# One core: additions of an expert sum without empty places, six row buffers, full-height fourth down product, contexts unrolled with three weight slots

**Profiler page.** The page is one execution under the profiler, slowest core; times in us unless marked ns, Lnnn a source line. Parts: engine busy times, 40 slices in busy tenths (PEclk is TensorE's granted clock), DMA queues, the critical chain, the costliest instruction groups (busy, mean ns, idle before and its releaser), DMA issues. The chain is left out here.

```text
span 1976.4 us, 37423 instructions
## 1 busy us (share of the span) xinstructions
PE 1656.6 (84%) x12199; PEld 1026.9 (52%) x12199; DVE 1224.9 (62%) x2716; ACT 1061.9 (54%) x2656; POOL 640.1 (32%) x480
## 2 busy tenths in 40 slices
PE   3778999999999878998896678562599999999993
PEld 2555756646656544554554445442355555555551
DVE  3656796797787886687696666767433333333332
ACT  1336855846747636566574766531644444444441
POOL 2442503404405300000000213212166666666661
PEclk9679999999999978999998989675599999999996
DMA  6650030120120248767775000114178878887877
GB/s 185 215 196 1 27 97 14 33 86 12 49 73 17 66 159 278 249 221 249 253 245 193 1 18 24 30 40 124 41 136 180 199 163 182 171 170 164 170 123 233
DMA packets 139819, 251.29 MB, mean 127 GB/s; under 512 B 26038, under 2 KB 77494, under 8 KB 139266
## 3 DMA queue, kind: packets, MB, share of 16 engines
q1 hardware_dynamic: 110306, 203.82, 32.3%
q0 software_dynamic: 29344, 45.29, 14.1%
HBM read 175.00 MB, written 99.61 MB: 139 GB/s over the span
## 5 line engine op out<-in xcount | busy, mean ns | idle before, releaser
L2623 PE MATMUL g_ps<-ring,xT 128*128 x1572 | 300.3, 327 | 0.7 <-issue 0.5
L992 POOL TENSOR_TENSOR pr<-pr,sm 100x1444 f32<-100x1444 f32 x64 | 166.2, 2597 | 361.7 <-DVE sm L1024 361.7
L2572 POOL DMA_INDIRECT acc<-rows,slot_rows x131 | 208.5, 1592 | 141.3 <-ACT rows L2705 85.4
L2645 PE MATMUL d_ps<-ring,hT 128*128 (+1 forms) x655 | 190.4, 383 | 8.1 <-ACT hT L2691 8.0
L2729 DVE SCALAR_TENSOR_TENSOR hf<-sg,g_ps 128x192 f32<-128x192 f32 x131 | 46.4, 354 | 241.5 <-ACT sg L2678 241.5
L2623 PEld LDWEIGHTS g_ps<-ring,xT 128*128 128x128 f16 x1572 | 142.1, 98 | 71.6 <-issue 5.8
L2562 POOL DMA_INDIRECT xg<-xtab,slot_sources x131 | 137.6, 1050 | 86.8 <-issue 75.9
L1019 DVE TENSOR_REDUCE sm<-s_banks 100x2 f32<-100x722 f32 x128 | 115.8, 905 | 76.1 <-PE s_banks L763 75.6
L916 ACT ACTIVATE pr<-s_banks,sm 100x361 f32<-100x361 f32 x256 | 142.1, 567 | 34.2 <-DVE sm L1019 30.1
L763 PE MATMUL s_banks<-kvp,qp 128*100 128x361 f16 x768 | 138.6, 317 | 9.1 <-ACT pr L916 4.7
L820 PE MATMUL o_bank<-cT,N_hi 128*128 128x400 f16 x512 | 129.4, 335 | 0.0
(11 more groups left out here) (323 smaller groups left out, 3901.5 us busy)
## 6 DMA issues: line engine op xcount, KB each, us to landing
split_f<-in_gu SPq DMA_DIRECT2D x64, 384.0 KB, 4.1
split_gu<-split_o SPq DMA_DIRECT2D x64, 384.0 KB, 2.9
ring<-split_gu SPq DMA_DIRECT2D x32, 768.0 KB, 5.7
head<-in_head SPq DMA_DIRECT2D x16, 864.0 KB, 5.5
tern_w<-in_tern SPq DMA_DIRECT2D x48, 256.0 KB, 3.0
split_f<-in_down SPq DMA_DIRECT2D x32, 384.0 KB, 4.0
split_d<-split_o SPq DMA_DIRECT2D x32, 384.0 KB, 3.4
ring<-split_d SPq DMA_DIRECT2D x32, 256.0 KB, 6.4
```

Source lines behind the costliest of these rows:

```text
L992: nc.gpsimd.tensor_tensor(pr[:, s % 3], pr[:, s % 3], small[:, s % 3, 2, :].unsqueeze(2).to_broadcast([SEQ, 4, KEYS]), ALU.mult).then_inc( ...
L2572: nc.gpsimd.indirect_dma_start(out=core.acc[i % NACC][:, :], out_offset=bass.IndirectOffsetOnAxis(ap=core.slots[:, i:i + 1], axis=0), in_= ...
L2623: last = nc.tensor.matmul(g_ps[i % 2][:, 0:2 * INTER], xT[:, i % 2, a * KT + k, :], ring(i, (2 * k + w) * 2 * INTER, 2 * INTER), start=((k ...
L2645: last = nc.tensor.matmul(d_ps[i % 2][:, :], hT[0:parts, i % 2, pair, :], ring(i, D + col * DIM, DIM, parts), start=(n == 0), stop=(n == 4))
```

**Timings so far.**

| what | value |
|---|---|
| three runs | 1974.25, 1982.61, 1984.58 us |
| profiled execution | 1978.22 us, its span 1976.4 us |
| ScalarE's first context copy | starts at 35.40 us |
| ScalarE's high part of N for heads 0, 4, 8, 12 | starts at 36.42, 62.34, 91.89, 119.36 us |
| first load of the next stage (`kvp`) is issued | at 143.2 us |
| share of the DMA engines at 40 to 50, 50 to 60, 70 to 80 us | 0.84, 0.91, 0.90 |
| TensorE from 1600 to 1700 us | 100.00 us busy, granted clock 1.00, DMA share 0.84 |
| start of a tile's down products | 1621.71, 1625.56, 1629.42 us |
| first and last down product | 1431.6 and 1943.1 us |

**Reference program.**

```python
x = x + L0_xattn(layernorm(x), ctx, ...)      # kv_rope = ctx * cos + rotate_half(ctx) * sin; 16 heads
x = x + L0_ffn(layernorm(x), ...)             # ternary weights
x = x + L1_xattn(layernorm(x), ctx, ...)
x = x + L1_ffn(layernorm(x), ...)
# L1_ffn, T = 1600 tokens, 32 experts of 192, at most 8 of them per token:
topv, topi = top_k(softmax(x @ gate.T), 8)
active = topv / topv.sum() * alpha >= 0.05    # at least the best one stays
combine[t, topi] = routing_weights            # zero where not active, rows sum to 1
for e in range(32):
    acc += (silu(x @ g_e.T) * (x @ u_e.T)) @ d_e.T * combine[:, e]
```

**Change tried.** In `prepare` the loops over batches are unrolled. The head weights get a third slot; a context is loaded before, not after, the one two earlier is stored; the rows of x come in four loads spread over the stage instead of two at its start, and `kr` in the middle instead of the start. Each engine takes the head weights' product before the context. In the experts the list of additions is now that of the gather, whose empty places lie outside the bounds and are skipped; the spare rows go. The weighed rows have six buffers instead of three. The fourth down product uses 128 rows instead of 64, over ring rows that are set to zero in the routing stage. The sum that the last tile does not use is read back first, after its own additions. Left out below: declarations, index changes that follow from the loops, and the routing list's names.

```diff
@@ -356,30 +357,38 @@
...
-                def load_head(h, p):
-                    sp.wait_ge(n_sum.sem, n_sum.room(h))
-                    sp.wait_ge(c_sum.sem, c_sum.room(h))
-                    sp.dma_start(head[:, p], w["head"][h]).then_inc(w_in[p].sem, 16)
+                def load_head(h):
+                    if h >= NH:
+                        sp.wait_ge(n_sum.sem, n_sum.after(h - NH))
+                        sp.wait_ge(c_sum.sem, c_sum.after(h - NH))
+                    sp.dma_start(head[:, h % NH], w["head"][h]).then_inc(w_in[h % NH].sem, 16)
+
+                def load_rows(c):
+                    arrived = (x_even, x_odd)[c % 2]
+                    if c >= 2:
+                        sp.wait_ge(arrived, 16 * (c // 2))
+                    sp.dma_start(core.x_rows[:, c * CB:(c + 1) * CB, :],
+                                 w["x"][c * CB:(c + 1) * CB].rearrange("b s d -> s b d")).then_inc(arrived, 16)
 
                 saved.start(sp)
                 load_context(0, 0)
                 sp.dma_start(cos[:, :, :], w["cos"]).then_inc(tab_in, 16)
                 sp.dma_start(sin[:, :, :], w["sin"]).then_inc(tab_in, 16)
-                sp.dma_start(core.x_rows[:, 0:CB, :], w["x"][0:CB].rearrange("b s d -> s b d")).then_inc(x_first, 16)
-                load_head(0, 0)
+                load_head(0)
+                load_rows(0)
                 load_context(1, 1)
-                load_head(1, 1)
-                sp.dma_start(core.x_rows[:, CB:BATCH, :], w["x"][CB:BATCH].rearrange("b s d -> s b d")
-                             ).then_inc(x_rest, 16)
-                sp.dma_start(kr[:, :, :], w["krT"]).then_inc(kr_in, 16)
-                with sp.Fori(0, BATCH // 2 - 1) as i:
-                    for p in range(2):
-                        b = i * 2 + p
-                        save_context(b, p)
-                        load_context(b + 2, p)
-                        load_head(b + 2, p)
-                save_context(BATCH - 2, 0)
-                save_context(BATCH - 1, 1)
+                load_head(1)
+                load_head(2)
+                for b in range(BATCH):
+                    if b + 2 < BATCH:
+                        load_context(b + 2, b % 2)
+                    save_context(b, b % 2)
+                    if b + NH < BATCH:
+                        load_head(b + NH)
+                    if b % CB == 0 and b // CB + 1 < NCH:
+                        load_rows(b // CB + 1)
+                    if b == BATCH // 2:
+                        sp.dma_start(kr[:, :, :], w["krT"]).then_inc(kr_in, 16)
                 for p in range(2):
                     sp.wait_ge(saved[p].sem, saved[p].after(BATCH // 2 - 1))
 
@@ -390,7 +399,7 @@
...
                 half = DC // 2
-                with pool.Fori(0, BATCH // 2) as i:
...
                     ring.start(pe)
                 ln.start_pe(pe)
                 pe.wait_ge(core.made, IDENT_MADE)
-                with pe.Fori(0, BATCH // 2) as i:
-                    for p in range(2):
-                        n = i * 2 + p
-                        turn_latent(i, n, p)
-                        turn_keys(n, p)
-                        inner(i, n, p)
-                        ln.turn(pe, n, p)
-                        outer(n, p)
+                for n in range(BATCH):
+                    p = n % 2
+                    inner(n, p)
+                    turn_latent(n // 2, n, p)
+                    ln.turn(pe, n, p)
+                    turn_keys(n, p)
+                    outer(n, p)
 
@@ -475,21 +485,18 @@
                                          ).then_inc(f_hi.sem, 1)
 
                 ln.root(act, 0)
-                act.wait_ge(kr_in, 16)
-                nc.scalar.activation(core.kr_hi[:, :, :], kr[:, :, :], ACT.Copy, scale=KR_SCALE).then_inc(kr_hi, 1)
-
-                def chunk(c):
-                    for bi in range(CB):
-                        n, p = c * CB + bi, bi % 2
-                        context_hi(c * (CB // 2) + bi // 2, n, p)
-                        inner_hi(n, p)
-                        ln.high(act, n, p)
-                        outer_hi(n, p)
-
-                with act.Fori(0, NCH - 1) as c:
-                    chunk(c)
-                    ln.root(act, c + 1)
-                chunk(NCH - 1)
+                for n in range(BATCH):
+                    p = n % 2
+                    inner_hi(n, p)
+                    ln.high(act, n, p)
+                    if n % CB == CB - 1 and n + 1 < BATCH:
+                        ln.root(act, n // CB + 1)
+                    context_hi(n // 2, n, p)
+                    outer_hi(n, p)
+                    if n == BATCH - CB - 1:
+                        act.wait_ge(kr_in, 16)
+                        nc.scalar.activation(core.kr_hi[:, :, :], kr[:, :, :], ACT.Copy, scale=KR_SCALE
+                                             ).then_inc(kr_hi, 1)
 
@@ -517,29 +524,28 @@
...
-                dve.wait_ge(x_first, 16)
+                dve.wait_ge(x_even, 16)
                 ln.statistics(dve, 0)
-                dve.wait_ge(kr_hi, 1)
-                nc.vector.scalar_tensor_tensor(core.kr_lo[:, :, :], kr[:, :, :], KR_SCALE, core.kr_hi[:, :, :],
-                                               ALU.mult, ALU.subtract)
-
-                def chunk(c, more):
-                    for bi in range(CB):
-                        n, p = c * CB + bi, bi % 2
-                        ln.norm(dve, n, p, bi)
-                        context_lo(n, p)
-                        inner_lo(n, p)
-                        ln.low(dve, n, p)
-                        outer_lo(n, p)
-                        if more:
-                            dve.wait_ge(x_rest, 16)
-                            ln.moments(dve, n + CB, bi)
-                    if more:
+                ln.norm(dve, 0, 0, 0)
+                for n in range(BATCH):
+                    c, bi, p = n // CB, n % CB, n % 2
+                    inner_lo(n, p)
+                    ln.low(dve, n, p)
+                    if bi < CB - 1:
+                        ln.norm(dve, n + 1, 1 - p, bi + 1)
+                    elif n + 1 < BATCH:
                         ln.statistics(dve, c + 1, taken=True)
-
-                with dve.Fori(0, NCH - 1) as c:
-                    chunk(c, True)
-                chunk(NCH - 1, False)
+                        ln.norm(dve, n + 1, 1 - p, 0)
+                    context_lo(n, p)
+                    outer_lo(n, p)
+                    if bi in (1, 2) and c + 1 < NCH:
+                        dve.wait_ge((x_odd, x_even)[c % 2], 16 * ((c + 1) // 2 + 1))
+                        for j in (2 * bi - 2, 2 * bi - 1):
+                            ln.moments(dve, (c + 1) * CB + j, j)
+                    if n == BATCH - CB - 1:
+                        dve.wait_ge(kr_hi, 1)
+                        nc.vector.scalar_tensor_tensor(core.kr_lo[:, :, :], kr[:, :, :], KR_SCALE,
+                                                       core.kr_hi[:, :, :], ALU.mult, ALU.subtract)
 
@@ -1607,8 +1613,8 @@
...
     top, cut = Steps(core, "gate_top", per=CB), Steps(core, "gate_cut", per=CB)
-    core.xtab = nc.dram_tensor("xtab", [ROWS, XCOLS], F32, kind="Internal").ap()
-    core.acc = [nc.dram_tensor(f"acc{k}", [ROWS, DIM], F32, kind="Internal").ap() for k in range(2)]
+    core.xtab = nc.dram_tensor("xtab", [TOK, XCOLS], F32, kind="Internal").ap()
@@ -1681,12 +1687,11 @@
                 sp.dma_start(gf[:, :, :], gate.rearrange("(k p) e -> p k e", p=P)).then_inc(g_in, 16)
                 sp.dma_start(alpha[:, :], alpha_in.to_broadcast([SEQ, 1])).then_inc(g_in, 16)
                 sp.wait_ge(cleared, 1)
-                sp.dma_start(core.acc[0][TOK:ROWS, :], zero[:, 0:DIM]).then_inc(acc_set, 16)
-                sp.dma_start(core.xtab[TOK:ROWS, :], zero[:, :]).then_inc(acc_set, 16)
-                full = ROWS // P * P
-                sp.dma_start(core.acc[1][0:full, :].rearrange("(r p) d -> p r d", p=P),
-                             zero[:, 0:DIM].unsqueeze(1).to_broadcast([P, ROWS // P, DIM])).then_inc(acc_set, 16)
-                sp.dma_start(core.acc[1][full:ROWS, :], zero[0:ROWS - full, 0:DIM]).then_inc(acc_set, 16)
+                full = TOK // P * P
+                for a in range(1, NACC):
+                    sp.dma_start(core.acc[a][0:full, :].rearrange("(r p) d -> p r d", p=P),
+                                 zero[:, 0:DIM].unsqueeze(1).to_broadcast([P, TOK // P, DIM])).then_inc(acc_set, 16)
+                    sp.dma_start(core.acc[a][full:TOK, :], zero[0:TOK - full, 0:DIM]).then_inc(acc_set, 16)
 
@@ -2234,7 +2239,7 @@
...
-NX, NACC, NO = 8, 2, 3
+NX, NACC, NO = 8, 2, 6
@@ -2393,11 +2396,12 @@
                 const(nc.gpsimd.memset(tiles[:, :, :], 0.0))
                 const(nc.gpsimd.iota(token[:, :], [[SEQ, BATCH]], base=1, channel_multiplier=1,
                                      allow_small_or_imprecise_dtypes=True))
-                const(nc.gpsimd.iota(spare[:, :], [[0, 1]], base=TOK + 1, channel_multiplier=1,
```

(87 more changed lines are left out.)

**Outcome.** Run time went down by 2.4%.

The changed kernel takes 1931.32 us (median of 4 runs, 1928.67 to 1936.49), the kernel before 1980.57 us beside it. The ratio is 0.9757, 95% interval [0.9723, 0.9792]: faster by 41 to 55 us. The profiled execution took 1932.4 us, its span is 1930.6 us, 45.8 us less than before.

A forecast was written before the change was run, and what follows sets the result against it. TensorE was taken to bound the expert loop, and bytes to set a floor for the contexts. Gains of 28 + 6 + 4 + 25 = 63 us take 1982.6 to 1920 us, range 1896 to 1948 us.

The forecast's parts named there:

- Full height gives back 0.21 us a tile, 28 us: Expert loop, down product: 128 rows in the fourth product save 0.21 us a tile, 28 us over 131 tiles.
- The additions hold the loop up rarely: Expert loop: additions to memory seldom stall it; fewer added rows and six buffers remove most stalls, some 6 us.
- The sum of loop and stalls, 34 us: Expert loop: 28 us from full height plus 6 us from fewer added rows and six buffers.
- Six buffers help: Expert loop: six buffers, with fewer added rows, remove most of the loop's stalls, some 6 us together.
- At the end 4 us: Kernel end: the first sum is read back during the last addition, which takes 4.53 us; 4 us gained.
- Contexts, 13 us at the start and 12 us from shorter chunks: Context stage: earlier first context and shorter four-head chunks give 25 us; next stage starts near 118 instead of 143 us.
- the bytes as the floor: Context stage: DMA engines already work at 0.84 to 0.91 in busier stretches, so bytes limit the gain to 25 us.
- The first term: Context stage start: ScalarE's first context starts near 22 instead of 35.4 us, some 13 us.
- The second: Context stage: chunks of four heads, 26 to 30 us apart, shrink by some 4 us each, 12 us in all.
- The way to a slower kernel: Expert loop: additions leaving places out take 9.29 us each, a tile every 4.65 us, kernel 2058 us; slower given 0.03.

**Why the forecast time came about, and which steps of it were wrong.**

The forecast was 63 us less, 1920 us; measured were 49 us less, 1931.3 us. The time lies in the stated range, which was 52 us wide, and the main part of the gain is where it was looked for, but two steps failed, on the additions and on the contexts, and a third came out right by luck.

The main cause of the outcome is the loop over 131 expert tiles, 32.2 of the 45.8 us between the two profiles, and it takes two parts of the change together: the fourth down product at full height, and additions to memory that leave out the empty places. These two alone, in the kernel before, brought it from 1980.3 to 1948.1 us.

- *Full height gives back 0.21 us a tile, 28 us.* Right for one tile. The weight load with 64 rows had started only after 0.42 us of idle time, the next after 0.23 us; now five loads run in one group, the products take 1.08 instead of 1.29 us, and a tile 3.645 instead of 3.856 us. With the product alone put back to 64 rows the changed kernel took 1961.8 us, 30.5 us more; the loops of the two profiled executions differ by 21.8 us. The Trainium skill, page "TensorEngine Tiling (Array Packing)", section "Key Properties", says that changing the tiling mode drains TensorE. If a product with 64 rows among ones with 128 counts as such a change, this trace agrees, with the 0.42 and 0.23 us.
- *The additions hold the loop up rarely; fewer of them and six buffers bring 6 us.* This step failed, by treating the two gains as independent. The sum of loop and stalls, 34 us, came out near the measured 32.2 us, yet that hides the error: the height alone does not bring its 28 us. With only the full height in the kernel before, the ratio was 0.998 [0.995, 1.0009]: at the quicker pace more additions came late, and the loop took 497.7 us, 24 us of it stalls. With the empty places left out as well, and three buffers as before, the ratio was 0.9849 [0.981, 0.9889] and the loop took 476.3 us. So the additions had been close to a second limit, hidden under the slow product. The sign was there: the DMA engines at 0.84 of their time in the loop, and additions waiting for earlier ones 15 times, 29.9 us in all. Whether the added bytes make them late, or that they fall on the same 128 spare rows again and again, was not separated.
- *Six buffers help.* No run shows it. Full height with six buffers and the empty places still added stayed at 1970.0 us, a ratio of 0.9971 [0.9939, 1.0003]. ScalarE no longer waited for a buffer, but additions still waited for earlier ones, 48.1 us in 21 waits, and with them the gathers, which GpSimd issues behind the additions. Without the empty places three buffers were enough.
- *At the end 4 us, from reading the first sum during the last addition.* The size came, from the last down product to the end it is 29.3 instead of 33.3 us, but by luck: with full height and no empty places, and both sums still read after the last addition, it was already 31.4 us, as that addition took 2.72 instead of 4.53 us. The earlier reading is left with some 2 us, and beside it the last addition took 8.39 us.
- *Contexts, 13 us at the start and 12 us from shorter chunks, with the bytes as the floor.* The first term held: the first context is stored 12.4 us earlier. The second did not come at all: from the first to the last of 16 stores it is 99.0 us after and 97.1 us before, and ScalarE still begins chunks of four heads 27 to 30 us apart. Heads within a chunk follow sooner, but the step from one chunk to the next takes 11.6 to 14.0 us instead of 7.2 to 8.2. The stage ends 10.9 us earlier in the two profiles, not 25, and that is most of the difference between forecast and result. Bytes are not the floor that explains it: with 10.2 MB of head weights left out, a third of the stage's bytes, the next stage started only 5.5 us earlier. A part was a new wait, as the rows of x are now loaded just before VectorE needs them: with these loads a chunk earlier the next stage started 8.1 us earlier. Both numbers are from one profile each, and two profiles with the same new stage differ by 1.9 us. What sets the rest was not settled. Where the layer norm's statistics fall, VectorE is busy for 9.28 of 10 us and TensorE has half its clock (0.50), so the engines' own work may be the limit, but no run took that work away, and with the bytes left out GpSimd still waited 47.1 us for contexts.
- *The way to a slower kernel: additions that leave places out take 9.29 us each, as one stalled addition did.* It did not come: additions without empty places waited for earlier ones for 5.7 us in all, in four cases.

**What to carry to other kernels.**

Before a stage that is bound by one engine is made quicker, read what runs beside it and is nearly full, here the DMA engines at 0.84 of their time: of the 28 us that 0.21 us a tile should have given, the faster product alone brought 14 in the profiled loop and 5 by the medians, and the rest came only when the additions were made smaller. Look at what a wait hangs on before adding buffers: here additions also wait for one another, and twice the buffers left that as it was. A wait seen in a stage is no measure of what can be gained there: GpSimd's waits for contexts fell from 73.2 to 55.4 us, and the stores of contexts are still spread over 99 us.

**What the runs showed of the hardware.**

In this loop one 64-row product among 128-row ones cost 0.21 us, about the time of a whole product of 512 columns (1.08 us for five). A skipped place of an indirect addition still shows as a packet, but a small one: there are 29,344 packets with and without empty places, for 45.29 and 21.29 MB, and the page counts 11,753 more packets under 512 bytes. An addition of a tile's rows is slower beside a plain reading of another sum: the last one took 8.30 to 8.45 us in four traces with the first sum read beside it, and 2.72 us in one without that reading, all without empty places.
